# Layer-norm squares on another engine, and a causal mask in two pieces, in a fused attention and FFN kernel

### What does this kernel compute?

```python
q, k, v = x @ Wq + bq, x @ Wk + bk, x @ Wv + bv        # 16 heads of 64
# windows of 128 queries; keys are those of the window and of the one before,
# causal inside the window, nothing before a sequence's first window
attn = softmax(where(masked, -max, q k^T * 64**-0.5))
x = layernorm(x + (attn v) @ Wo + bo)                  # eps 1e-5, no gain or bias
x = layernorm(x + x @ W.T + b + (x @ V_r) @ C.T)       # rank-32 correction
```

### What was edited?

The squares of both layer norms go from VectorE to ScalarE, as an activation with the function Square that also sums along the row. The multiplication with the causal mask, one VectorE operation over all eight score groups, becomes two operations over four groups each; each waits for the exponentials of its own four groups.

```diff
-            tok = kb.emit("ve", lambda e: e.scalar_tensor_tensor(
-                out=aofm[:].rearrange("p c f -> p (c f)"), in0=ybuf[:],
-                scalar=1.0, in1=ybuf[:], op0=ALU.mult, op1=ALU.mult,
+            tok = kb.emit("ac", lambda e: e.activation(
+                aofm[:].rearrange("p c f -> p (c f)"), ybuf[:], AF.Square,
                 accum_out=cols[:, C_VAR:C_VAR + 1]),
-                waits=yres.rd() + R["aofm"].wr() + R["cols2"].wr(), inc="ve")
+                waits=yres.rd() + R["aofm"].wr() + R["cols2"].wr(), inc="ac")
...
-                ep_cur = ep[:].rearrange("p g (hhjt x) -> p (g hhjt) x",
-                                         x=128)[:, 1::2, :]
-                mask_waits = []
-                for g in range(8):
-                    mask_waits += R[f"ep{g}"].rd()
-                tok = kb.emit("ve", lambda e, epc=ep_cur: e.tensor_tensor(
-                    out=epc, in0=epc,
-                    in1=m01[:].unsqueeze(1).broadcast_to([128, 16, 128]),
-                    op=ALU.mult),
-                    waits=mask_waits + R["m01"].rd(), inc="ve")
-                for g in range(8):
-                    R[f"ep{g}"].did_wr(tok)
+                for glo, ghi in ((0, 4), (4, 8)):
+                    ep_cur = ep[:].rearrange(
+                        "p g (hhjt x) -> p (g hhjt) x",
+                        x=128)[:, 1::2, :][:, 2 * glo:2 * ghi, :]
+                    mask_waits = []
+                    for g in range(glo, ghi):
+                        mask_waits += R[f"ep{g}"].rd()
+                    tok = kb.emit("ve", lambda e, epc=ep_cur, n=2 * (ghi - glo):
+                                  e.tensor_tensor(
+                        out=epc, in0=epc,
+                        in1=m01[:].unsqueeze(1).broadcast_to([128, n, 128]),
+                        op=ALU.mult),
+                        waits=mask_waits + R["m01"].rd(), inc="ve")
+                    for g in range(glo, ghi):
+                        R[f"ep{g}"].did_wr(tok)
```

### What does the profiler show before the change?

The page is one execution under the profiler, slowest core; times in us unless marked ns, Lnnn a source line. Parts: engine busy times, 40 slices in busy tenths (PEclk is TensorE's granted clock), DMA queues, the critical chain, the costliest instruction groups (busy, mean ns, idle before and its releaser), DMA issues.

```text
span 2350.7 us, 36908 instructions; the slowest of 8 cores (2344.8 to 2350.7 us)
## 1 busy us (share of the span) xinstructions
PE 1709.3 (73%) x12924; PEld 876.1 (37%) x12924; DVE 941.4 (40%) x2030; ACT 708.2 (30%) x1125; POOL 419.8 (18%) x297
## 2 busy tenths in 40 slices
PE   0117696887879686887869686887869787886965
PEld 0003343443434343443434343443434343443432
DVE  1112334535343543535343543535343443535343
ACT  1200324233232324234242324234242324233242
POOL 0010012112031212111131212111131211211121
PEclk9988797988979898888979898888979898888977
DMA  5521011101111110101111110101111110201000
GB/s 186 167 56 44 19 55 30 62 14 41 41 42 45 36 56 29 63 13 34 46 46 45 35 56 28 63 13 34 46 46 45 34 57 20 72 11 36 10 28 27
DMA packets 111290, 107.57 MB, mean 46 GB/s; under 512 B 89602, under 2 KB 89602, under 8 KB 111108
## 3 DMA queue, kind: packets, MB, share of 16 engines
q1 hardware_dynamic: 101892, 71.66, 10.5%
q0 software_dynamic: 9216, 33.56, 3.6%
HBM read 54.81 MB, written 33.55 MB: 38 GB/s over the span
## 4 chain that ended last, share of the span: by engine, by line
PE 58%; DVE 14%; ACT 12%; issue 6%; DMA 4%; SPq 2%; POOL 1%; DVEq 1%; ACTq 1%; POOLq 0%
PE p L394 13%; PE p L647 10%; PE ps L647 9%; PE p L488 9%; ACT ep L731 8%; PE ps L669 5%; PE p L669 5%; DVE y L454 3%; DVE aofm L541 3%; DVE y L514 3%; ACT outb L579 2%; PE ps L426 2%; DVE ao L826 2%; PE u L767 2%; SPq L603 2%
## 5 line engine op out<-in xcount | busy, mean ns | idle before, releaser
L710 PE MATMUL ps<-qfm,kfm 64*128 64x128 bf16 x1792 | 177.0, 253 | 283.1 <-ACT ep L731 280.0
L394 PE MATMUL p<-wo,aofm 128*128 128x512 bf16 x1024 | 330.5, 495 | 0.0
L526 POOL DMA_DIRECT2D out<-outb x64 | 36.7, 573 | 1638.7 <-DVE x2fm L414 1574.7
L731 ACT ACTIVATE ep<-ps 128x512 bf16<-128x512 f32 x496 | 296.2, 597 | 83.9 <-PE ps L710 8.4
L557 ACT ACTIVATE cols<-cols,eps_c 128x1 f32<-128x1 f32 x128 | 37.7, 294 | 781.8 <-DVE cols L552 781.8
L488 PE MATMUL p<-wt,x2fm 128*128 128x512 bf16 x1024 | 234.7, 383 | 0.0
L710 PEld LDWEIGHTS ps<-qfm,kfm 64*128 64x128 bf16 x1792 | 109.2, 107 | 332.0 <-issue 327.2
L432 DVE CAST xr<-ps 32x128 bf16<-32x128 f32 x64 | 17.8, 279 | 494.3 <-PE ps L426 494.3
L679 ACT CAST v_sb<-p 128x512 bf16<-128x512 f32 x64 | 37.5, 586 | 513.2 <-PE p L669 513.2
L394 PEld LDWEIGHTS p<-wo,aofm 128*128 128x128 bf16 x1024 | 119.4, 122 | 190.9 <-issue 139.8
L541 DVE SCALAR_TENSOR_TENSOR aofm<-y 128x1024 bf16<-128x1024 f32 x128 | 156.8, 1225 | 19.9 <-DVE cols L537 12.7
(11 more groups left out here) (89 smaller groups left out, 2037.3 us busy)
## 6 DMA issues: line engine op xcount, KB each, us to landing
x_sb<-x SPq DMA_DIRECT2D x16, 2048.0 KB, 8.4
out<-outb POOLq DMA_DIRECT2D x64, 512.0 KB, 3.0
xfm<-xb SPq DMA_TRANSPOSE x512, 2.3
y<-Wq SPq DMA_DIRECT2D x8, 512.0 KB, 4.5
y<-Wk SPq DMA_DIRECT2D x8, 512.0 KB, 4.1
y<-Wv SPq DMA_DIRECT2D x8, 512.0 KB, 4.1
y<-Wo SPq DMA_DIRECT2D x8, 512.0 KB, 4.1
y<-Wf SPq DMA_DIRECT2D x8, 512.0 KB, 4.4
```

The costliest lines, as they stand in the source:

```text
L394: fns = [(lambda e, ci=ci, b=bank, h=half: e.matmul(b[:], aofm[:, ci, :], wo[:, ci, h * 512:(h + 1) * 512], start=(ci == 0), stop=(ci == N ...
L710: e.matmul(b[:, r:r + 128], ks, qs, start=True, stop=True))
L731: tok = kb.emit("ac", lambda e, b=bank, g=g: e.activation(ep[:, g, :], b[:], AF.Exp, scale=0.125), waits=bres.rd() + eres.wr(), inc="ac")
```

### How long did it take before?

| | |
|---|---|
| time, median of 3 (us) | 2352.95 (2351.61 to 2353.78) |
| profiled execution: its time / its span (us) | 2352.28 / 2350.7 |
| mean granted TensorE clock, all cores | 0.870 to 0.871 |
| busy share TensorE / VectorE / ScalarE / GpSimd | 73% / 40% / 30% / 18% |
| chain that ended last, TensorE / VectorE / ScalarE | 58% / 14% / 12% |
| squares L541, VectorE, x128 | 156.8 us busy, 1225 ns each |
| mask L748, VectorE, x64 | 87.2 us busy, 1363 ns each |
| function table loads of ScalarE | 1, of 1283 ns |

### What was predicted before the run?

The main loop was taken as bound by a serial engine-to-engine chain per 128-token window. 112 norms x 0.5 us = 56 us, less a fifth, 45 us, gave 2308 us, range 2285 to 2338.

### Faster or slower?

Faster: a run takes 2.3% less time than it did.

The change made the kernel faster: 2299.3 us (2296.7 to 2304.34, 8 runs) against 2353.16 us (2351.61 to 2356.66, 8 runs), a ratio of 0.9772 with a 95% interval of 0.9761 to 0.9783, 54 us. The profiled execution took 2297.61 us, with spans of 2283.2 to 2296.1 us and granted clocks of 0.871 to 0.874 on the cores. VectorE's busy time fell from 941 to 794 us, ScalarE's rose from 708 to 855.

A forecast was written before the change was run, and what follows sets the result against it.

The forecast's parts named there:

- these prices: Per norm on ScalarE: 1.04 us for the squares, 0.20 for reading the accumulator, 0.1 back; 1.34 us against 1.86 before.
- the saving per norm: In each layer norm, from the small add to the variance step: 1.86 us becomes 1.34 us, 0.5 us saved.
- The count: Layer norms on the main loop's chain: 64 first norms and about 48 second norms, 112 in all.
- the fifth taken off: Deduction from the norms' 56 us for handovers that wait for something else, leaving 45 us.
- the forecast of 45 us: Whole kernel: 112 norms at 0.5 us give 56 us; less a fifth, 45 us saved.
- The mask: Causal mask in two pieces: some 0.2 us more on VectorE, nothing at the end; mask over at 1232.8, first reader 1235.0.
- The feared table load: In each norm, Square needs another function table: two loads of 1.28 us, about 2600 us slower in all; chance 6%.

### Why was the prediction right, and which terms of it were mis-sized?

**The main cause.** The kernel went from 2353.2 to 2299.3 us because the layer norms, which lie on the chain that sets every window's length, became shorter: with the squares on ScalarE, two small VectorE operations of the norm (the sum of the two halves, the square of the mean) run beside the squares and not before and behind them. In a window without q, k and v projections (a plain window), the stretch from the reciprocals of the softmax sums to the output projection became 0.57 us shorter with the first norm changed alone, 0.70 us with the second alone, and 1.28 us with both (18.06 to 16.78 us).

**It is the overlap, not the other engine.** With the squares on ScalarE but the old order kept by two waits, 0.20 of the 1.28 us were left; the span of core 0 fell by 10 us in place of 51, and the time of the slowest core was 0.9997 of before (0.9987 to 1.0007). From these prices the saving per norm was set at 0.5 us for both norms; it was 0.56 us in the first, and in the second, whose time before the prediction had not read, 0.69 us.

**The count held.** The prediction let the first norm count in all 64 windows and the second only in the 48 without projections, since TensorE covers it with the projections elsewhere. Changed alone, each of them shortened a plain window in full, and the two added up. In the 15 windows with projections the second norm alone gave nothing in this stretch of core 0: 54.7 us, where before had 54.6; 0.2 us of that are the rank-32 matmuls ahead of the output projection, which took 0.80 us there in place of 0.61.

**Mis-sized were the saving per norm and the fifth taken off.** The prediction counted 112 norms at 0.5 us, 56 us, and took a fifth off for handovers that wait for something else. No such wait showed up: up to the output projection, plain windows got the whole 1.28 us. What was lost was lost, nearly all of it, to TensorE's clock, which the sum had left out. On core 0 the sum without a loss is 48 x 1.28 + 16 x 0.56 = 70 us, and the span fell by 50.6 us (2346.7 to 2296.1). Of the 20 us between, 13.9 us lie in the output projection, whose 1024 matmuls were busy for 343.6 us in place of 329.7 (in one plain window after the granted clock there was 0.72, in one before 0.75). Another 4.4 us lie in the rank-32 matmuls ahead of it (63.1 us in place of 58.7): in 11 of the 15 windows with projections they took 1.01 us at a granted clock of 0.50 in place of 0.61 us at 1.00, which ate most of the first norm's 0.56 us there. So 28% was lost, where 20% had been taken off for a wrong reason. A norm saving too small and a loss too small partly cancelled: that the forecast of 45 us lies so near the 54 is in part luck.

**The mask.** The prediction said that its two pieces cost VectorE about 0.2 us and the end nothing. They cost 0.17 us of VectorE a window (2 x 767 against 1363 ns). With the mask alone changed the time was 1.0026 of before (1.0007 to 1.0045), but the windows were the same to 0.01 us, since TensorE reaches the mask's first reader over 2 us after its end. With the squares changed, the runs with and without the split could not be told apart (0.9798 and 0.9809 of the time before).

**The feared table load did not come.** The prediction gave 6% to the case that Square needs another function table, with two loads of 1.28 us in each norm. The trace after has one load, as before, so Square ran from the same set as Ln, Exp, Identity and Copy. The Trainium skill ("ScalarE: Activation LUTs", Table sets: the hidden batching unit) says that cheap functions stand in every set, Copy and Identity among those it names; that they needed no load of their own agrees. It does not name Square there.

**Open.** Why the granted clock falls more in one program than in another was not found, nor why cores 4 to 7 of one chip ran the q and k projections slower. TensorE's wait ahead of the exponentials became shorter (5.53 us in a window before, 4.83 after), and still the output projection behind it had the lower clock. No run held the clock fixed.

### What carries over to other kernels?

Here the move to another engine paid by what could then run beside the moved operation, and hardly by the instruction itself. Where a serial chain passes between engines, look at the small operations before and behind it, and count where the chain's next consumer lies. Judge a small change by the length of the stretch it touches as well as by the total, because the granted clock of another stretch can take the gain back, and an ablation can look like no gain at all. The split of a piece of work that ended 2 us before its reader brought nothing.

### What did the runs show of the hardware?

TensorE's granted clock differed from program to program, though the matmuls were the same. With the first norm alone changed, core 0 had a granted clock of 0.858 and spent 358 us on the output projection; with the old order kept it had 0.878 and 326 us; before it had 0.870 and 330 us. The mean over the span does not tell what one stage got: the whole change had 0.872 and spent 344 us there. The levels came back in repeated runs of the same program: the first norm alone gave 0.857 to 0.859 on cores 0 to 3 in seven of its ten runs. So a change of half a microsecond per window moved the time of an untouched stage by up to 29 us.
